# Attention by one tile table: row maxima four tiles ahead, embedding a batch ahead, all four rotations on POOL

## The edit

The ring's uses are one list over the whole kernel (USES) instead of segments, and one table by tile number within a batch (0 to 71) places every extra. The maxima of group K are spread evenly over the 18 tiles that end four tiles before the group begins (before: over 13 tiles, the 4th to the 16th, of the group before it); VectorE joins them right behind the last reduction, and TensorE turns them at the next tile, behind its banks of the following group and its sums. The embedding of batch b + 2 (before: b + 1) is made in body b at tiles 52 to 55, with the token rows asked for at the body's start and its norm statistics at the body's end. Statistics, deviation and routing of VectorE are cut into smaller pieces. From batch 1 on all four rotations run on POOL, in the order (1, 0), (0, 0), (1, 1), (0, 1); batch 0 is as before. Stores and loads of SyncE and the copies, the bias and the placing of rows on POOL are put in a new order.

```diff
-MAX_FROM, MAX_TILES = 3, 13
...
-POST_USES = {(2, k): [("aT", k)] for k in range(4)} | {(3, k): [("wo", k)] for k in range(4)} \
-    | {(11, k): [("x2T", k)] for k in range(4)} | {(12, 0): [("logit", 0)]} | {(16, 0): [("rt", 0)]}
-ROUTE_AT = {(13, 0): 0, (14, 0): 1, (15, 0): 2, (15, 2): 3, (16, 2): 4, (17, 0): 5}
-GATES_AT = (14, 1)
+LEAD = 4
+TILE_AT = [(s, k) for s in range(STEPS) for k in range(TILES_OF_STEP[s % NSTEP])]
+NTILES = len(TILE_AT)
+def max_at(tile):
+    K, n = divmod(tile + LEAD, TILES_OF_GROUP)
+    K += 1
+    if K >= NG * B:
+        return K, range(0)
+    return K, range(-(-n * len(MAXB) // TILES_OF_GROUP), -(-(n + 1) * len(MAXB) // TILES_OF_GROUP))
 QK_ORDER = (4, 5, 0, 1, 6, 7, 2, 3)
-PRE_USES = {(1, k): [("emb", k)] for k in range(4)} | {(5, k): [("xT", k)] for k in range(4)} \
-    | {(6 + k // 4, k % 4): [("qk", QK_ORDER[k])] for k in range(8)} \
-    | {(8, k): [("v", k)] for k in range(4)}
+EXTRAS = {8 + k: ("aT", -1, k) for k in range(4)} | {12 + k: ("wo", -1, k) for k in range(4)} \
+    | {16 + k: ("xT", 1, k) for k in range(4)} | {20 + k: ("qk", 1, QK_ORDER[k]) for k in range(8)} \
+    | {32 + k: ("v", 1, k) for k in range(4)} | {40 + k: ("x2T", -1, k) for k in range(4)} \
+    | {44: ("logit", -1, 0), 50: ("rt", -1, 0)} | {52 + k: ("emb", 2, k) for k in range(4)}
+ROUTE_AT = {45: 0, 46: 1, 47: 2, 48: 3, 49: 4, 51: 5, 52: 6, 53: 7}
...
+def turned_max(b, n):
+    K, rest = divmod(NTILES * b + n + LEAD, TILES_OF_GROUP)
+    return [K] if rest == 0 and K < NG * B else []
...
-        DVE_ROT, FIRST_ROT = [(0, 0), (1, 1)], [(0, 0), (0, 1), (1, 1)]
+        DVE_FIRST, POOL_ROT = [(0, 0), (0, 1), (1, 1)], [(1, 0), (0, 0), (1, 1), (0, 1)]
...
@@ POOL
+            def body(b):
+                if b:
+                    copy_values(b, 3)
+                if b + 1 < B:
+                    for i, c in POOL_ROT:
+                        turn(b + 1, i, c)
+                    for g in (0, 1):
+                        copy_values(b + 1, g)
+                add_bias(b)
+                if b:
+                    place_rows(b - 1)
+                if b + 1 < B:
+                    copy_values(b + 1, 2)
@@ VectorE
+            def maxima(K, m):
...
+                if m + 1 == len(MAXB):
+                    shift(K)
...
+            def between(b, n):
+                if b + 1 < B:
+                    if n < NT:
+                        normalise(b + 1, 0, (n,))
+                if b:
+                    if 16 <= n < 20:
+                        norm_stats(b - 1, 1, (2 * n - 32, 2 * n - 31))
+                    if 20 <= n < 23:
+                        deviation(b - 1, 1, n - 20)
+                    if 36 <= n < 40:
+                        normalise(b - 1, 1, (2 * n - 72, 2 * n - 71))
+                    if n in ROUTE_AT:
+                        route(b - 1, ROUTE_AT[n])
+                if b + 2 < B:
+                    if n == 41:
+                        embedding_operands(b + 2)
+                    if 58 <= n < 62:
+                        norm_stats(b + 2, 0, (2 * n - 116, 2 * n - 115))
+                    if 62 <= n < 65:
+                        deviation(b + 2, 0, n - 62)
@@ TensorE
+            def body(b):
+                for n, (s, k) in enumerate(TILE_AT):
+                    score_tile(b, s, k, n)
+                    K, ms = max_at(NTILES * b + n)
+                    for m in ms[:2]:
+                        max_bank(K, m)
+                    if s or b:
+                        at = (b, s - 1) if s else (b - 1, STEPS - 1)
+                        if k == 1:
+                            sum_step(*at, 0)
+                        if k == (2 if TILES_OF_STEP[s % NSTEP] > 2 else 1):
+                            sum_step(*at, 1)
+                    for m in ms[2:]:
+                        max_bank(K, m)
+                    for K in turned_max(b, n):
+                        max_turn(K)
+                    for use in extra_of(b, n):
+                        extra(use)
+                    if k + 1 == TILES_OF_STEP[s % NSTEP]:
+                        for K, half in turns_of(b, s):
+                            turn_half(K, half)
```

More of the change, by code:

```diff
@@ L163, in copied_in @@
[L163 to L178, removed]
@@ new lines, with extra_of, turns_of, copied_in @@
+ROUTE_AT = {45: 0, 46: 1, 47: 2, 48: 3, 49: 4, 51: 5, 52: 6, 53: 7}
+GATES_AT = 46
+def extra_of(b, n):
+    name, off, k = EXTRAS.get(n, ("", 0, 0))
+    return [(name, b + off, k)] if name and 0 <= b + off < B else []
+def turns_of(b, s):
+    g, t = divmod(s, NSTEP)
+    if t == 3:
+        return [(NG * b + g, 0)]
+    return [(NG * b + g - 1, 1)] if t == 1 and NG * b + g else []
+def copied_in(b, s):
+    return turns_of(b, s + 1) if s + 1 < STEPS else []
+def turned_max(b, n):
+    K, rest = divmod(NTILES * b + n + LEAD, TILES_OF_GROUP)
+    return [K] if rest == 0 and K < NG * B else []
@@ new lines, in all_uses @@
+def all_uses():
+    r = [("emb", 0, k) for k in range(4)] + [("xT", 0, k) for k in range(4)] + [("qk", 0, k) for k in QK_ORDER]
+    r += [("v", 0, k) for k in range(4)] + [("emb", 1, k) for k in range(4)]
+    r += [("max", 0, m) for m in range(len(MAXB))] + [("mT", 0)]
+    r += [("max", K, m) for K, ms in (max_at(tile) for tile in range(-LEAD, 0)) for m in ms]
+    for b in range(B):
+        for n, (s, k) in enumerate(TILE_AT):
+            K, ms = max_at(NTILES * b + n)
+            r += [("max", K, m) for m in ms] + [("mT", K) for K in turned_max(b, n)] + extra_of(b, n)
+            if k + 1 == TILES_OF_STEP[s % NSTEP]:
+                r += [("turn", K, half) for K, half in turns_of(b, s)]
+    r += [("turn", NG * B - 1, 1)] + [(name, B - 1, k) for name in ("aT", "wo", "x2T") for k in range(4)]
+    return r + [("logit", B - 1, 0), ("rt", B - 1, 0)]
@@ L197, in by_act @@
     return u[0] in ACT_USES
[L200 to L229, removed]
+USES = all_uses()
+USE_AT = {u: n for n, u in enumerate(USES)}
+ACT_COUNT = list(itertools.accumulate(by_act(u) for u in USES))
+DVE_COUNT = [n + 1 - a for n, a in enumerate(ACT_COUNT)]
 def build(nc, ins, out):
@@ L480, in attention, with wait_freed, take, wait_filled @@
         LOADS = 9
-        NTILES = NG * TILES_OF_GROUP
         N_W = 10
         block = ctx.enter_context(nc.Block())
[L485 to L492, removed]
+        def wait_freed(eng, use):
+            n = USE_AT[use]
+            if by_act(use):
+                eng.wait_ge(ring_freed_act, ACT_COUNT[n])
+            else:
+                eng.wait_ge(ring_freed_dve, DVE_COUNT[n])
+        def take(pe, use):
+            n = USE_AT[use]
             if n >= NB:
[L494 to L497, removed]
+                wait_freed(pe, USES[n - NB])
             return ring[n % NB]
[L500 to L508, removed]
+        def wait_filled(eng, use):
+            eng.wait_ge(ring_filled, USE_AT[use] + 1)
+        def filled(eng, use):
+            wait_filled(eng, use)
+            return ring[USE_AT[use] % NB]
+        def rotary(eng, ops, b, i, c, buf, rot_sem, start, n):
             cols = slice(c * 512, (c + 1) * 512)
@@ L539, in rotary, with dve_rotary @@
             ins.then_inc(rot_sem, 1)
-        DVE_ROT, FIRST_ROT = [(0, 0), (1, 1)], [(0, 0), (0, 1), (1, 1)]
+        DVE_FIRST, POOL_ROT = [(0, 0), (0, 1), (1, 1)], [(1, 0), (0, 0), (1, 1), (0, 1)]
         def turn_start(b, i, c):
[L545 to L553, removed]
+            if b == 0:
+                return (rot_pool, 0) if (i, c) == (1, 0) else (rot_dve, ROT * DVE_FIRST.index((i, c)))
+            return rot_pool, ROT * (1 + len(POOL_ROT) * (b - 1) + POOL_ROT.index((i, c)))
+        def dve_rotary(eng, b, i, c, n):
+            rotary(eng, nc.vector, b, i, c, 0, *turn_start(b, i, c), n)
         def store_parts(eng, b, i, c):
@@ L654, in _ @@
             stacks(1)
[L655 to L661, removed]
+            store_h(1)
+            shift_rows(0)
+            for b in range(B):
+                body(b)
+            store_h2(B - 1)
             sp.wait_ge(h2_out, 16 * B)
@@ L782, in gates, with body @@
                 nc.scalar.activation(r_e[:], r_l[:], ACT.Exp).then_inc(gates_exp, 1)
-            def body(b, rg, pre, post):
-                done = 0
-                for s in range(STEPS):
-                    for k in range(TILES_OF_STEP[s % NSTEP]):
-                        exps(b, s, k, done)
-                        done += 1
-                        if k == 1:
-                            for g, half in copied_in(s, post):
-                                copy_sums(b, g, half)
-                        for use in extra_uses(s, k, pre, post):
-                            if by_act(use):
-                                evac(rg, use, b + 1 if (s, k) in PRE_USES else b - 1)
-                        if post and (s, k) == GATES_AT:
-                            gates(b - 1)
-            rg = Ring("pro")
+            def body(b):
+                for n, (s, k) in enumerate(TILE_AT):
+                    exps(b, s, k, n)
```

(206 more changed lines are left out.)

267 lines of the change are left out of this document (85 added, 182 removed).

## The program it belongs to

```python
def reference(x, ...):
    h = tok(x, emb_table, proj_w, proj_b, window)   # (8, 1024, 256)
    h = h + attn(layernorm(h))
    return h + ffn(layernorm(h))

def attn(x):
    q, k, v = (x @ W.T + b).reshape(B, T, H, D) ...
    q, k = apply_rope(q, sin, cos), apply_rope(k, sin, cos)
    scores = einsum('bqhd,bkhd->bhqk', q, k) / sqrt(D)
    probs = softmax(where(causal, scores, -inf))
    return einsum('bhqk,bkhd->bqhd', probs, v).reshape(B, T, C) @ Wo.T + bo

def ffn(x):
    gates = softmax(xf @ w_router.T)
    ... top 2, position in the expert by cumsum, capacity 1280, weights normalised
    hidden = silu(xf @ w_gate.T)
    for e in range(8):
        y = y + combine[:, e:e + 1] * (hidden @ w_down[e].T)
```

## Baseline

| | before |
|---|---|
| time, median of 3 | 2362.65 us (2358.33 to 2368.78) |
| profiled execution | 2384.4 us |
| its span | 2382.6 us |
| mean granted TensorE clock | 0.891 |
| TensorE busy | 1884.0 us (79%) |
| VectorE busy | 1338.4 us (56%) |
| ScalarE busy | 789.3 us (33%) |
| POOL busy | 548.5 us (23%) |

### Profiler output for the unedited kernel

One profiled execution on the slowest core, in us unless ns is written; L12 is line 12 of the kernel. 1 busy time (PEld: TensorE's weight loads), 2 busy tenths in 40 slices (PEclk: granted clock), 3 DMA queues, 4 the chain that ended last, 5 costly groups with the idle time before them and its releaser, 6 DMA issues. The chain is left out here.

```text
span 2382.6 us, 29964 instructions
## 1 busy us (share of the span) xinstructions
PE 1884.0 (79%) x11930; PEld 1100.7 (46%) x11930; DVE 1338.4 (56%) x2858; ACT 789.3 (33%) x945; POOL 548.5 (23%) x408
## 2 busy tenths in 40 slices
PE   2654787787879887987797779887888987299997
PEld 2532343444344434443444344334434444288886
DVE  2264566667756775677567656766676762111111
ACT  1110434433434343434343334343434443011111
POOL 0230040022022211222122202220312003244444
PEclk9986899998889888988898889788988998599999
DMA  8115204321442143214321422252135202245453
GB/s 224 48 55 98 47 27 80 67 45 41 76 95 45 41 86 85 45 41 100 71 45 54 94 68 41 66 101 71 19 80 109 46 3 71 90 74 90 83 90 49
DMA packets 107776, 164.54 MB, mean 69 GB/s; under 512 B 13220, under 2 KB 94884, under 8 KB 101302
## 3 DMA queue, kind: packets, MB, share of 16 engines
q1 hardware_dynamic: 78310, 122.60, 23.2%
q0 software_dynamic: 17664, 27.87, 6.4%
q10 hardware_dynamic: 11664, 12.17, 2.0%
HBM read 80.07 MB, written 82.00 MB: 68 GB/s over the span
## 5 line engine op out<-in xcount | busy, mean ns | idle before, releaser
L878 DVE TENSOR_REDUCE mx<-ring 128x1 f32<-128x512 f32 (+3 forms) x1216 | 734.8, 656 | 428.8 <-PE ring L1163 369.3
L766 ACT ACTIVATE probs<-st 128x1024 f32<-128x1024 f32 x576 | 580.2, 1024 | 772.7 <-PE st L1188 585.6
L1159 PE MATMUL ring<-ks,qs 96*128 96x512 bf16 (+3 forms) x1536 | 444.4, 350 | 77.5 <-DMA ks<-parts 37.2
L1185 PE MATMUL st<-qs,ks 98*128 98x512 bf16 (+3 forms) x1536 | 418.7, 351 | 38.2 <-DMA qs<-mT 26.0
L1199 PE MATMUL pv<-probs,vals 128*32 128x512 f32 (+3 forms) x3072 | 347.6, 578 | 0.6 <-ACT sums L778 0.6
L1159 PEld LDWEIGHTS ring<-ks,qs 96*128 96x128 bf16 x1536 | 155.7, 101 | 314.6 <-DVE mx L878 140.7
L1185 PEld LDWEIGHTS st<-qs,ks 98*128 98x128 bf16 x1536 | 156.8, 104 | 184.5 <-DMA qs<-mT 62.5
L1188 PE MATMUL st<-b 128*128 128x128 bf16 x1024 | 203.6, 230 | 0.0
L1163 PE MATMUL ring<-b 128*128 128x128 bf16 x1024 | 202.8, 227 | 0.0
L706 POOL DMA_INDIRECT xslot<-xn,slot x128 | 124.0, 969 | 317.4 <-DVE xn L1004 277.2
L1199 PEld LDWEIGHTS pv<-probs,vals 128*32 128x32 f32 x3072 | 88.4, 121 | 192.8 <-issue 183.8
(11 more groups left out here) (148 smaller groups left out, 1955.7 us busy)
## 6 DMA issues: line engine op xcount, KB each, us to landing
parts<-parts_sb SPq DMA_DIRECT2D x32, 768.0 KB, 3.8
ks<-parts SPq DMA_DIRECT2D x192, 128.0 KB, 7.4
qs<-parts SPq DMA_DIRECT2D x32, 384.0 KB, 5.4
xslot<-blank ACTq DMA_DIRECT2D x8, 1325.0 KB, 18.5
xs<-xslot SPq DMA_DIRECT2D x40, 265.0 KB, 2.8
h_rows<-h SPq DMA_DIRECT2D x8, 1024.0 KB, 4.5
qs<-parts SPq DMA_DIRECT2D x32, 256.0 KB, 7.3
hp<-h_rows SPq DMA_DIRECT2D x8, 1024.0 KB, 13.4
```

The lines of the kernel that those rows point to most:

```text
L766: nc.scalar.activation(dst, src, ACT.Exp, scale=SCALE).then_inc(exp_done, 1)
L878: nc.vector.tensor_reduce(dst, src, AX.X, ALU.max).then_inc(ring_freed_dve, 1)
L1159: mm = nc.tensor.matmul(bank[:, n * w:(n + 1) * w], qs[0:STACK, (NG * b + g) % NBUF, h_, P * i:P * (i + 1)], ks[0:STACK, (NG * b + g) % NB ...
L1185: mm = nc.tensor.matmul(tile[:, o + col:o + col + w], ks[0:STACK + 2, (NG * b + g) % NBUF, h_, P * j:P * (j + 1)], qs[0:STACK + 2, (NG * b ...
```

## Measured

Run time went down by 11.5%.

The changed kernel takes 2093.07 us (median of 4, 2092.36 to 2096.82) against 2365.53 us for the kernel before in the same comparison: a ratio of 0.8855, 95% interval 0.883 to 0.888, or 272 us less. The profiled execution spans 2095.0 us (2382.6 before), at a mean granted TensorE clock of 0.925 (0.891).

What follows compares the result with a forecast made beforehand. The prediction took TensorE to set the pace in the steady part, short of time only through named waits: 2363 - 182 - 55 = 2126, called 2130 us, 8 times in 10 between 2040 and 2240 us.

Steps and rivals of the forecast that it cites:

- The turn, the embedding and the shifted row: TensorE's waits of 62.7, 37.2 and 11.6 us in 19 groups go: 5.9 us per group, 182 us over some 31 groups.
- scaling up the steady part: Waits counted in 19 groups from 660 to 1780 us, 58.9 us a group, were carried over to some 31 groups.
- Half of the other ring waits: Of TensorE's ring waits of 21.2 + 20.0 + 13.6 + 12.7 us, half goes: 1.8 us per group, 55 us.
- Fewer pauses may lift the clock, set against new waits: TensorE's granted clock, 0.87 to 0.90 in the steady part, may rise; set against new waits, with no size of its own.
- POOL's four rotations: Per batch: 14.8 us each, about 60 us from tile 21 to 122 us; keys there near 138, wanted near 142 us.
- The rival in which the rotations come 40 us late in every body: POOL and VectorE hold each other up in seven bodies: 280 us of waiting against 237 gained, 2405 us; slower given 0.06.

## Looking back

### Why the prediction was right

The forecast was 2130 us, between 2040 and 2240, and faster; it came out at 2093 us. The main cause was foreseen: TensorE sets the pace of attention, and the change takes away pauses in which it waited for VectorE, the token rows and the shifted row. TensorE's idle time fell by 187 us. Its busy time, for the same 11930 matmuls, fell by 100 us besides, and this the forecast did not count.

That the number came so near is in part luck, for two misses cancel. The forecast took 237 us (182 + 55) out of the waits and nothing out of the busy time; the profiled executions show 187 us of idle time, 50 less, and 100 us of busy time. With the 187 us alone the kernel would have stood near 2178 us, still inside the range.

No single part carries the 272 us. With one part put back into the changed kernel, the time rose by 85.5 us (the turn of the maxima straight behind their last bank), 54 us (the embedding one batch ahead), 52 us (the maxima in 13 tiles instead of 18) and 46 us (two rotations on VectorE). These add to 238 us; the other 34 us lie in what was not put back alone, such as the smaller pieces of VectorE's work and the orders of SyncE and POOL, or in what the parts do together, and stay open.

Point by point:

- *The turn, the embedding and the shifted row would give back 182 us.* The mechanism held, the size was 40 us too high: the turn's wait fell from 96.1 to 19.0 us (17.2 on the reductions, 1.8 on issue), the embedding's from 50.5 to 11.2 us (9.7, and 1.5 ahead of the bodies), the row's from 26.0 to nothing: 142 us in all. The three were 172.6 us in the whole execution before, so that 10 us of the miss come from scaling up the steady part and 30 us from waits that stayed. With the turn alone put back the pauses returned at 107 us, so it is the place of the turn that hides them, not VectorE's smaller load.
- *Half of the other ring waits, 55 us.* The waits on reductions at four kinds of ring banks (the maxima, the transposes, the value and output projections, the turned sums), 101.6 us before, are 62.8 us after: 39 us. The maxima's own wait doubled, from 28.5 to 57.2 us, while the other three nearly vanished (73.1 to 5.6 us). The parts that were to bring this gain are worth more than these waits: put back alone, two rotations on VectorE cost 46 us and the maxima in 13 tiles 52 us, of which 29 us are busy time.
- *Fewer pauses may lift the clock, set against new waits.* This is the term that was mis-sized: put at nothing, it hid the fall of the busy time by 100 us. The clock rose from 0.891 to 0.925. In the trace TensorE was granted the lower of its two levels, 1.2 GHz, for 518 us before and 314 us after, and was busy in 359 and 209 us of them. Two equal score matmuls start 0.32 us apart at this level (907.82 us in the changed kernel's trace) and 0.17 us apart at 2.4 GHz (912.72 us); as durations in the trace, they take 0.42 and 0.27 us. At either ratio the 150 us less of slow busy time are worth some 54 to 70 us, an estimate from these rows. The rest goes with fewer interruptions: busy time falls into 400 unbroken stretches before and 258 after. The clock does not follow idle time as such: it was 0.912 with the turn's pauses put back and 0.916 with the embedding's, but 0.930 with the two rotations put back, which also added 46 us of idle time.
- *POOL's four rotations take about 60 us, end near 122 us of the body, and the keys come barely in time, some 4 us before they are needed.* In the first body they came too late. TensorE waited there 7.6 us for them, the only such wait in a body:

```profile
348.35 0.26 PE L1119 MATMUL ring<-ks,qs 96*128 96x128 bf16 x1 [7.63 <-DMA ks<-parts]
```

In a later body the rotations ran from 847.46 to 904.99 us, 57.5 us; SyncE issued the last load of the first group's new keys at 912.41, and TensorE first read them at 935.39:

```profile
902.86 2.13 POOL L490 TENSOR_TENSOR parts_sb<-qk,parts_sb 128x1024 bf16<-128x1024 f32 x1
```

```profile
912.41 0.42 SPq L549 DMA_DIRECT2D ks<-parts  x1
```

```profile
935.39 0.31 PE L1119 MATMUL ring<-ks,qs 96*128 96x128 bf16 x1
```

In the first body the keys could be read 8.7 us after the last load was issued (339.63 to 348.35). With as much here the margin was about 14 us, an estimate. What differs is the pace of the tiles: from the rotations' start to the first read lie 29 tiles, for which the forecast gave 80 us (2.8 us a tile); they take 88 us in this body and some 67 us, without the wait, in the first one. The rival in which the rotations come 40 us late in every body did not come about.

What the runs did not bear out is that the lead by itself is the gain. In the kernel before, with the maxima ended at the 14th tile instead of the 16th and the turn at the 17th tile, the time was 2328.66 us (0.9848 of before): the turn's wait became the score's wait for the row's transfer, 94.0 us. With the turn at the 15th tile it was 2365.18 us, as before, with 61.4 us of waiting for the row, which stood behind stack loads and an output store in SyncE's queue, 40.4 us at the turn and 66.6 us at the maxima's banks. In the new table the place of the turn alone is worth 86 us; there the next group's banks fill the lead, and the score waits for no row.

### What to carry to other kernels

A wait that ends a chain of small steps (join, turn, copy, transfer) was hidden here only where the whole chain was led and other work of the waiting engine lay in between; with the turn led and the transfer not, the wait showed up at the next link. Put one part of a large rearrangement back at a time, as well as doing it alone: here the leading of the turn was worth 86 us in the new order and 0 to 37 us in the old one. When pauses on the pacing engine go, its busy time may fall as well, here by 100 us; but do not count it pause by pause, as the four parts put back one at a time changed it by 13, 3, -3 and 29 us.

### What the runs showed of the hardware

Some of VectorE's small operations grow long beside POOL's rotations. In the changed kernel, timeline of VectorE in the body whose rotations begin at 847.46 us, a join of the maxima while POOL rotates:

```profile
874.61 1.61 DVE L839 TENSOR_TENSOR mx<-mx 128x16 f32<-128x16 f32 x1
876.26 0.24 DVE L841 CAST mparts<-mx 128x32 bf16<-128x32 f32 x1
876.53 1.14 DVE L843 TENSOR_TENSOR mrest<-mx,mparts 128x32 f32<-128x32 f32 x1
877.70 1.21 DVE L846 CAST mparts<-mrest 128x32 bf16<-128x32 f32 x1
878.77 1.87 DVE L830 TENSOR_REDUCE mx<-ring 128x4 f32<-128x512 f32 x3
```

The operations in L839 and L843 took 0.17 and 0.22 us without POOL beside them, in the kernel before with the turn at the 15th tile. With two inputs in SBUF each, they stretch to 1.61 and 1.14 us, about the length of one of POOL's operations (1.27 to 2.13 us), while the reductions from PSUM stay at 0.62 us each (1.87 for three). The Trainium skill, "GPSIMD Engine Reference", section "1. Specifications", says that POOL's interface to SBUF is shared with VectorE, with contention for VectorE instructions in a two-port mode or with two SBUF inputs; the trace agrees for the two operations with two SBUF inputs. The last cast of the join, with one input, also took 1.21 us instead of 0.24; whether it ran in a two-port mode no run shows. Most of the 32 joins do not meet a rotation: the median of their first operation is 0.17 us. In this kernel it costs little that shows, as TensorE waits for a join only once, for 2.4 us.

A small transfer is not quick in company: in the kernel before with the turn at the 15th tile, the 16 KB row took 8.9 us from issue until the score could run, with nine stack loads issued just before it from the same queue and nine just behind it. Which of them held it up is not shown.
